# Loops written out, indices read from the block list itself, empty blocks' scatters unordered

## What was changed

All loops (over the middle batches and over the middle blocks, on each engine) are written out. The gather and the scatter take their indices from a column of `slot_tok`; the copies into `gather_tok` and `scatter_tok` are gone. There are two sets of 128 pad rows, and the last part's pads go to one or the other by the block's parity. `other_landed` is now worked out so that the 16 for the block before is added only where that block is of another expert and this one isn't empty. The core of the diff, leaving out hunks that rename variables, raise counts, drop unused buffers, or write out ScalarE's loop in the same way:

```diff
@@ -53,6 +53,7 @@
 
 PARTS = [(0, full_after(2), 2), (full_after(2), full_after(3), 3), (full_after(3), BLOCKS, 4)]
 ROW = N + E
+PADS = 2 * P
 GATHERS = 4
 PEELED = 14
 SPLIT_FROM = (0, 4, 6, 9)
@@ -286,9 +285,8 @@
 
         def batches(eng, step):
 
-            step(0, True, False)
-            with eng.Fori(1, NB - 1) as b:
-                step(b, False, False)
+            for b in range(NB - 1):
+                step(b, b == 0, False)
             return step(NB - 1, False, True)
 
         def split_tiles(j):
@@ -325,9 +323,11 @@
             sp.dma_start(wg_sb[:], wg).then_inc(wg_loaded, 16)
 
             sp.wait_ge(zeros_ready, 1)
-            sp.dma_start(xn_dram[TOKENS:TOKENS + P, 0:N], zero_rows).then_inc(pads_stored, 16)
-            sp.dma_start(xn_dram[TOKENS:TOKENS + P, N:ROW], zero_rows[:, 0:E]).then_inc(pads_stored, 16)
-            sp.dma_start(out[TOKENS:TOKENS + P, :], zero_rows).then_inc(pads_stored, 16)
+            pads = slice(TOKENS, TOKENS + PADS)
+            zeros = zero_rows.unsqueeze(1).broadcast_to([P, 2, N])
+            sp.dma_start(xn_dram[pads, 0:N].rearrange("(u p) n -> p u n", p=P), zeros).then_inc(pads_stored, 16)
+            sp.dma_start(xn_dram[pads, N:ROW].rearrange("(u p) n -> p u n", p=P), zeros[:, :, 0:E]).then_inc(pads_stored, 16)
+            sp.dma_start(out[pads, :].rearrange("(u p) n -> p u n", p=P), zeros).then_inc(pads_stored, 16)
 
             def load_w13(k):
                 sp.dma_start(w13_raw[k][:], w13[:, k, :, :].rearrange("p e f -> p (e f)")).then_inc(w13_loaded[k], 16)
@@ -581,16 +581,22 @@
             def take_blocks(part):
                 lo, hi, _ = PARTS[part]
                 dve.wait_ge(slots_done, part + 1)
-                nc.vector.tensor_scalar(slot_tok[:, lo:hi], ps_slot[:, lo:hi], pad_row[:, 0:1], None, ALU.add)
+                if part < len(PARTS) - 1:
+                    nc.vector.tensor_scalar(slot_tok[:, lo:hi], ps_slot[:, lo:hi], pad_row[:, 0:1], None, ALU.add)
+                else:
+                    then(nc.vector.tensor_scalar(sel[:, lo:hi], ps_slot[:, lo:hi], pad_row[:, 0:1], None, ALU.add))
+                    then(nc.vector.scalar_tensor_tensor(pad_shift[:, lo:hi], sel[:, lo:hi], float(TOKENS), pad_shift[:, lo:hi],
+                                                        ALU.is_ge, ALU.mult))
+                    nc.vector.tensor_tensor(slot_tok[:, lo:hi], sel[:, lo:hi], pad_shift[:, lo:hi], ALU.add)
                 then(nc.vector.tensor_copy(code[:, lo:hi], ps_blk[:, lo:hi]))
                 nc.vector.tensor_scalar(blk_e[:, lo:hi], code[:, lo:hi], 1.0, -1.0, ALU.max, ALU.add).then_inc(slots_ready, 1)
 
                 later, sooner = slice(lo + 1, hi), slice(lo, hi - 1)
-                then(nc.vector.tensor_tensor(same[:, later], code[:, later], code[:, sooner], ALU.is_equal))
-                then(nc.vector.scalar_tensor_tensor(same[:, later], code[:, later], 1.0, same[:, later], ALU.min, ALU.mult))
+                then(nc.vector.tensor_tensor(other[:, later], code[:, later], code[:, sooner], ALU.not_equal))
+                then(nc.vector.scalar_tensor_tensor(other[:, later], code[:, later], 1.0, other[:, later], ALU.min, ALU.mult))
                 if lo > 0:
-                    nc.vector.tensor_copy(other_landed[:, lo:lo + 1], all_before[:, lo:lo + 1])
-                nc.vector.scalar_tensor_tensor(other_landed[:, later], same[:, later], -16.0, all_before[:, later],
+                    nc.vector.tensor_scalar(other_landed[:, lo:lo + 1], before_those[:, lo:lo + 1], 16.0, None, ALU.add)
+                nc.vector.scalar_tensor_tensor(other_landed[:, later], other[:, later], 16.0, before_those[:, later],
                                                ALU.mult, ALU.add).then_inc(order_ready, 1)
                 dve.wait_ge(slots_ready, part + 1)
 
@@ -749,7 +755,10 @@
                 elif s == 12:
                     take_blocks(2)
 
-            for s in range(PEELED):
+            for s in range(BLOCKS - 1):
+                if s == PEELED:
+                    for h in range(2):
+                        w2_low(h)
                 e = expert_of(s)
                 if s > 0:
                     turn_g(s - 1)
@@ -762,14 +771,6 @@
                 for k in split:
                     w13_low(k, 1)
                 under_project(s)
-            for h in range(2):
-                w2_low(h)
-            with dve.Fori(PEELED, BLOCKS - GATHERS, GATHERS) as s:
-                for u in range(GATHERS):
-                    e = expert_of(s + u)
-                    turn_g(s + u - 1)
-                    gated(s + u, (PEELED + u) % GATHERS, e)
-                    turn_low(s + u + 1, (PEELED + u + 1) % 2)
             last = BLOCKS - 1
             e = expert_of(last)
             turn_g(last - 1)
@@ -987,9 +984,11 @@
             nc.gpsimd.iota(col_p_i[:], [[1, 1]], base=0, channel_multiplier=1).then_inc(const_pool, 1)
             nc.gpsimd.memset(neg_half[:], -0.5).then_inc(const_pool, 1)
             nc.gpsimd.memset(zero_rows, 0.0).then_inc(zeros_ready, 1)
-            nc.gpsimd.iota(all_before[:, 1:BLOCKS], [[16, BLOCKS // 2], [0, 2]], base=16, channel_multiplier=0,
+            nc.gpsimd.iota(before_those[:, 1:BLOCKS], [[16, BLOCKS // 2], [0, 2]], base=0, channel_multiplier=0,
                            allow_small_or_imprecise_dtypes=True).then_inc(const_pool, 1)
-            pool.wait_ge(const_pool, 6)
+            nc.gpsimd.iota(pad_shift[:], [[0, (BLOCKS + 1) // 2], [P, 2]], base=0, channel_multiplier=0,
+                           allow_small_or_imprecise_dtypes=True).then_inc(const_pool, 1)
+            pool.wait_ge(const_pool, 7)
 
             def normalise_probs(b, i):
                 pool.wait_ge(rinv_ready, T * b + i + 1)
@@ -1075,30 +1074,24 @@
             def gather(j, buf, rows, first=False):
                 if not first:
                     pool.wait_ge(g_ready, j - GATHERS + 1)
-                    own_wait()
-                nc.gpsimd.tensor_copy(gather_tok[:, buf:buf + 1], slot_tok[:, bass.ds(j, 1)]).then_inc(gather_tok_ready, 1)
-                pool.wait_ge(gather_tok_ready, j + 1)
                 own_wait()
                 nc.gpsimd.indirect_dma_start(xg[:, buf, :], None, xn_dram[0:rows, :],
-                                             bass.IndirectOffsetOnAxis(ap=gather_tok[:, buf:buf + 1], axis=0)
+                                             bass.IndirectOffsetOnAxis(ap=slot_tok[:, j:j + 1], axis=0)
                                              ).then_inc(xg_loaded[buf], 16)
 
             def scatter(j, par, rows):
 
-                few = isinstance(j, int) and j < 3
-                if not few or j == 2:
+                if j > 2:
+                    others = pool.value_load(other_landed[0:1, j:j + 1], min_val=16, max_val=16 * BLOCKS)
+                pool.wait_ge(y_ready, j + 1)
+                if j > 1:
                     pool.wait_ge(y_added[par], 8 * (j - par))
-                if not few:
-                    others = pool.value_load(other_landed[0:1, bass.ds(j, 1)], min_val=16, max_val=16 * BLOCKS)
-                nc.gpsimd.tensor_copy(scatter_tok[:, par:par + 1], slot_tok[:, bass.ds(j, 1)]).then_inc(scatter_tok_ready, 1)
-                pool.wait_ge(scatter_tok_ready, j + 1)
-                pool.wait_ge(y_ready, j + 1)
-                if not few:
+                if j > 2:
                     pool.wait_ge(y_added[1 - par], others)
                 elif j > 0:
                     pool.wait_ge(y_added[1 - par], 16)
                 own_wait()
-                nc.gpsimd.indirect_dma_start(out[0:rows, :], bass.IndirectOffsetOnAxis(ap=scatter_tok[:, par:par + 1], axis=0),
+                nc.gpsimd.indirect_dma_start(out[0:rows, :], bass.IndirectOffsetOnAxis(ap=slot_tok[:, j:j + 1], axis=0),
                                              y_sb[:, par, :], None, compute_op=ALU.add).then_inc(y_added[par], 16)
 
             def rows_there(part):
@@ -1114,7 +1107,7 @@
                 if batches_in < NB:
                     return batches_in * L
                 pool.wait_ge(pads_stored, 48)
-                return TOKENS + P
+                return TOKENS + PADS
 
             def both(j, u, rows):
                 gather(j + GATHERS, u % GATHERS, rows)
@@ -1122,13 +1115,8 @@
 
             def run(lo, hi, rows):
 
-                peeled = (hi - lo) % GATHERS if hi - lo >= 2 * GATHERS else hi - lo
-                for j in range(lo, lo + peeled):
+                for j in range(lo, hi):
                     both(j, j, rows)
-                if lo + peeled < hi:
-                    with pool.Fori(lo + peeled, hi - GATHERS + 1, GATHERS) as j:
-                        for u in range(GATHERS):
-                            both(j + u, lo + peeled + u, rows)
 
             for t in range(T):
                 xT_low(0, t)
@@ -1422,19 +1410,16 @@
             hidden(0, 0, e)
             turn(1, 1)
             pe.wait_ge(x2_ready, NB * T)
-            for s in range(1, PEELED):
```

(40 more changed lines are left out.)

## What the kernel has to compute

```python
# x (4, 512, 512), ctx (4, 512, 256), all float32
q, k = ctx @ Wq.T + bq, ctx @ Wk.T + bk                     # (4, 512, 128)
x = x + tanh(g_xattn) * (layernorm(x) @ softmax(q @ k.T).T)
h = layernorm(x).reshape(2048, 512)
p = sigmoid(h @ Wg.T)                                       # (2048, 8)
w = top-2 by p + bias, with p of the two divided by their sum, 0 elsewhere
g = silu(h @ W1[e].T) * (h @ W3[e].T) * w[:, e]             # e = 0..7, width 256
x = x + tanh(g_ffn) * sum_e g @ W2[e].T
```

## Baseline

| | before |
|---|---|
| median of 3 runs (lowest to highest) | 364.31 us (364.03 to 367.64) |
| profiled execution, its own time | 366.22 us |
| its span in the trace | 364.5 us |
| PE busy | 328.2 us, 90% |
| PEld busy | 238.2 us, 65% |
| DVE busy | 192.5 us, 53% |
| ACT busy | 149.0 us, 41% |
| POOL busy | 199.4 us, 55% |
| mean granted TensorE clock | 0.951 |

### One profiled run, no edit

One profiled execution on the slowest core, in us unless ns is written; L12 is line 12 of the kernel. 1 busy time (PEld: TensorE's weight loads), 2 busy tenths in 40 slices (PEclk: granted clock), 3 DMA queues, 4 the chain that ended last, 5 costly groups with the idle time before them and its releaser, 6 DMA issues.

```text
span 364.5 us, 6294 instructions
## 1 busy us (share of the span) xinstructions
PE 328.2 (90%) x1566; PEld 238.2 (65%) x1567; DVE 192.5 (53%) x499; ACT 149.0 (41%) x266; POOL 199.4 (55%) x290
## 2 busy tenths in 40 slices
PE   4779999799979989999999998999999999999920
PEld 2254867566767855576766676778777777777710
DVE  2367656995698446866499338333443333443300
ACT  1675754545442264655472542332233232332210
POOL 1636752764354362687657467655565666664331
PEclk9999999989696969999999999999999999999985
DMA  6999469219901735154453653665556656665423
GB/s 203 386 408 431 160 182 367 86 58 304 418 27 61 240 111 172 34 127 87 86 109 62 116 92 85 116 118 85 99 107 116 97 105 108 108 109 110 57 33 54
DMA packets 21763, 53.17 MB, mean 146 GB/s; under 512 B 3728, under 2 KB 3760, under 8 KB 20848
## 3 DMA queue, kind: packets, MB, share of 16 engines
q0 software_dynamic: 8800, 20.64, 31.8%
q1 hardware_dynamic: 12944, 32.31, 24.3%
HBM read 33.74 MB, written 19.21 MB: 145 GB/s over the span
## 4 chain that ended last, share of the span: by engine, by line
PE 47%; DMA 20%; DVE 13%; issue 7%; POOL 5%; ACT 3%; POOLq 1%; SPq 1%; DVEq 1%; ACTq 0%
PE ps_e L1345 19%; DMA out<-plain_ops,scatter_tok 16%; PE ps_a L1241 4%; PE ps_e L1241 4%; PE ps_a L1370 4%; PE ps_t L1249 3%; PE ps_a L1373 2%; DMA rows_sb<-x_rows 2%; DVE hots L555 2%; DMA xT_sb<-x_cols 2%; PE ps_e L1159 2%; PE ps_e L1170 2%; PE ps_a L1365 2%; PE ps_e L1355 2%; POOL probs_xg L1082 1%
## 5 line engine op out<-in xcount | busy, mean ns | idle before, releaser
L1101 POOL DMA_INDIRECT out<-plain_ops,scatter_tok x39 | 63.8, 1635 | 53.2 <-DMA out<-plain_ops,scatter_tok 33.7
L684 DVE SCALAR_TENSOR_TENSOR plain_ops<-plain_ops,probs_xg,ps_e 128x256 f32<-128x256 f32 x39 | 18.7, 479 | 82.0 <-ACT plain_ops L935 79.7
L1082 POOL DMA_INDIRECT probs_xg<-xn_dram,gather_tok x39 | 43.4, 1112 | 32.7 <-POOL gather_tok L1079 28.8
L935 ACT ACTIVATE plain_ops<-ps_e 128x256 f32<-128x256 f32 x39 | 14.9, 383 | 83.2 <-PE ps_e L1345 83.2
L941 ACT COPY plain_ops<-ps_a 128x512 f32<-128x512 f32 x39 | 22.9, 587 | 46.5 <-PE ps_a L1375 26.1
L1345 PE MATMUL ps_e<-w,split_ops 128*128 x137 | 38.3, 395 | 0.0
L1345 PE MATMUL ps_e<-w_hi,split_ops 128*128 x78 | 37.0, 483 | 0.0
L1241 PE MATMUL ps_a<-split_ops 128*128 128x512 f32 x96 | 32.2, 479 | 5.1 <-ACT split_ops L806 2.6
L1345 PE MATMUL ps_e<-split_ops 128*128 x136 | 35.3, 338 | 0.0
L1079 POOL COPY gather_tok<-slot_tok 128x1 int32 (+1 forms) x39 | 32.2, 825 | 4.5 <-DVE blk_e L586 4.4
L1241 PEld LDWEIGHTS ps_a<-split_ops 128*128 128x128 f32 x96 | 20.4, 219 | 14.9 <-issue 4.8
(11 more groups left out here) (176 smaller groups left out, 687.1 us busy)
## 6 DMA issues: line engine op xcount, KB each, us to landing
w<-w SPq DMA_DIRECT2D x5, 2048.0 KB, 12.8
rows_sb<-x_rows SPq DMA_DIRECT2D x8, 512.0 KB, 4.6
xT_sb<-x_cols SPq DMA_DIRECT2D x4, 1024.0 KB, 7.4
out<-rows_sb SPq DMA_DIRECT2D x8, 512.0 KB, 3.0
xn_dram<-rows_sb SPq DMA_DIRECT2D x8, 512.0 KB, 4.8
plain_ops<-ctx_cols SPq DMA_DIRECT2D x4, 512.0 KB, 6.8
w<-w SPq DMA_DIRECT2D x2, 1024.0 KB, 9.6
probs_xg<-xn_dram,gather_tok POOLq DMA_INDIRECT x39, 3.6
```

The source lines that it names most:

```text
L1082: nc.gpsimd.indirect_dma_start(xg[:, buf, :], None, xn_dram[0:rows, :], bass.IndirectOffsetOnAxis(ap=gather_tok[:, buf:buf + 1], axis=0)). ...
L1101: nc.gpsimd.indirect_dma_start(out[0:rows, :], bass.IndirectOffsetOnAxis(ap=scatter_tok[:, par:par + 1], axis=0), y_sb[:, par, :], None, c ...
```

## Measured

Change in run time: -3.2%.

The changed kernel takes 354.34 us in the median (352.89 to 354.79, four executions), against 365.64 us for the kernel before (364.03 to 367.64). The ratio is 0.968, with a 95% interval from 0.962 to 0.975: 11.3 us less.

A forecast was written before the change was run, and what follows sets the result against it. TensorE was taken to bound the steady part and scatters the end; the last scatter near 350.5 instead of 358.6 us, plus 5.9 us, gave 356.4 us, 8.1 less, with a range from 353.0 to 360.0.

The forecast's parts named there:

- the main mechanism: End of the kernel: empty blocks' scatters go without the one before, so the queue behind y should be gone; 8.1 us less.
- a term put at half a microsecond: Loop seams: writing out the loops may give half a microsecond.
- The sum for the end: Last y copied 349.6 to 350.2, scatter near 350.5 instead of 358.6, span ends 5.9 us on at 356.4: 8.1 less.
- were no block empty, scatters 5.2 us apart would still catch up 4.8 us: End of the kernel, with no empty block: scatters 5.2 us apart would still catch up by some 4.8 us.
- Some three at the end should be empty: Last of 39 blocks: 32 would hold all picks, eight experts add about half each, leaving some three empty.
- two were enough to free the last scatter: End of the block list: two empty blocks are enough for the forecast gain.
- The copies dropped from GpSimd: Two index copies fewer per block; GpSimd keeps issues of 1.11 and 1.64 us, well under TensorE's 4.2 a block.
- Written-out loops may give half a microsecond at their seams: Loop seams: a gain of perhaps half a microsecond, which twice the pad stores may take back.
- The rival, stalls in fetching the longer programs: TensorE stalls some 0.4 us in each of thirty blocks, ending at 369 us; slower by over 1% had chance 0.05.
- The larger pad stores: Loading stage: twice the pad stores may take back the half microsecond from the written-out loops.

## Afterwards

### Why the prediction was right in its time, and where its steps missed

The forecast was 356.4 us (353.0 to 360.0) for a kernel that took 354.34, from 365.64. The direction and the main mechanism held. The sum was 8.1 us and the change gave 11.3: the end of the kernel was sized about right, and a term put at half a microsecond was worth several. In steps, the new rule took the kernel from 366.23 to 359.17 us, writing out the two middle attention batches on top of it to 354.55, and all the rest to 354.34. That 356.4 lies only 2.1 us off is in part luck, since the sum starts from the span of the profile (364.5 us) and not from that execution's own time (366.22); from the latter it gives 358.1.

**The main cause, shown: scatters of empty blocks no longer wait for each other.** The prediction said that the kernel ended in a queue of scatters, each held until the one before had landed, and that freeing the empty blocks' scatters would let the last one go right behind its `y`. With only the new rule and the second set of pad rows put into the kernel before, it took 359.17 us instead of 366.23: 7.1 of the 11.3 us. With only the old rule put back into the changed kernel, it took 358.81 us instead of 354.34. The two differ (7.1 and 4.5), and the traces show most of the difference: in the kernel before, the scatters were late already ahead of the empty blocks. The scatter of block 32, the last filled one, started 3.1 us behind the start of its `y` copy (325.26 against 322.12), and only 1.4 us in the changed kernel with the old rule (316.39 against 314.97). From the start of that copy to the last scatter it is 36.5 us in the kernel before, 34.4 in the changed kernel with the old rule, and 29.1 with the new rule in either. So under the old rule the rest of the change shortened the end by 2.1 us. How much of that is the index copies and how much the loops over the blocks was not tried.

**The sum for the end, mis-sized by about one us.** Forecast were 8.1 us, with the last scatter 0.9 us after its copy starts and 5.9 us to the end of the span. The rule alone gave 7.1. In the changed kernel's trace the scatter goes 1.4 us after the copy starts, and the end comes 6.2 us after the scatter; both are a few tenths more than was put in. The prediction also said that, were no block empty, scatters 5.2 us apart would still catch up 4.8 us. No run has such a list; the nearest, the changed kernel with the old rule, had them 5.3 to 5.9 us apart and caught up the 2.1 us above.

**"Some three at the end should be empty": wrong.** It assumed that eight experts each leave half a block. Only four experts are chosen at all, 33 blocks are filled and six are empty. By the prediction's own sum two were enough to free the last scatter, so the forecast didn't hang on it (no run has another number). But it is why the queue was so long: six waits of 5.3 to 5.9 us in a row against 5.03 us of TensorE's work a block.

**The copies dropped from GpSimd: no gain of their own.** The prediction named them beside the rule as what clears the queue. With both copies put back and all else as changed, the kernel took 354.62 us against 354.34. GpSimd's work per block was under TensorE's 5.03 us with them too: in that kernel's trace its scatters come 4.65 us apart where they catch up. The copies only made scatters late in the middle, and once the waits are gone at the end this is caught up.

**"Written-out loops may give half a microsecond at their seams": the step that failed most.** They gave 1 to 5 us, from the loop over the two middle attention batches. With the rule, the loops over the blocks and the copies in place, writing out those batches alone took the kernel from 359.17 to 354.55 us. Putting the batch loop alone back into the changed kernel cost less: 355.17 and, run again, 357.72 us, against 354.34. Of 14 executions with the new rule and the batches written out, 12 took 355.33 us or less; of 14 with the batch loop, 3. The loops over the blocks gave nothing where the batches were written out: 354.55 with them in against 354.34. In the steady part a block takes 5.03 us in both.

The gain is not a seam's branch time, as far as the traces show. Where the time goes is one place of the last batches, near 109 us: TensorE needs an operand that VectorE splits off behind its one-hots (comparisons that mark the place of each pick in the block list). In three of four traces with the batch loop VectorE came to it at 108.9 to 109.2 us, TensorE stood still for 1.3 to 2.5 us in the middle of a group of products, and the clock granted from 110 to 120 us was 0.66, so that the next 24 products took 7.1 us (kernel before) and 8.1 (with the rule alone) instead of 5.7. In none of four traces without the loop was VectorE that late (105.1 to 106.8 us), and there the clock was 1.00. In the traces of 359.86 and 355.10 us, which differ in this loop alone, TensorE is 0.14 us apart ahead of that place and 5.0 behind it, and the spans differ by 4.9.

Why VectorE is late differs. With the rule alone, four of its eight one-hots fell beside a subtraction of 128x512 elements on GpSimd, where one takes 1.3 us and not 0.34, and they took 6.02 us instead of 4.08. In the kernel before it had waited 2.15 us for a product of TensorE, and two small operations took about a microsecond each beside GpSimd's subtraction. The fourth trace with the loop, an execution of 353.65 us, had no such wait. So the loop doesn't force it; it moves the engines against each other so that it happens more often. Why it does, which engine's loop does it, and what made the clock fall there were not isolated.

On that sharing the Trainium skill (GPSIMD Engine Reference, section "Key points") says that GpSimd shares its SBUF interfaces with VectorE and contends with VectorE instructions that have two SBUF inputs or run in a two-port mode. By that, the trace agrees: in the kernel before, an add of two tiles in SBUF (the engines' on-chip memory) took VectorE 0.94 us beside GpSimd's subtraction (0.17 without), while a reduction of one tile there took its usual 0.21.

**The rival, stalls in fetching the longer programs, didn't come.** Instruction DMA rose from 0.22 to 0.34 MB, and TensorE's blocks stayed 5.03 us apart. The larger pad stores took 8.8 us to land instead of 7.0 early on. TensorE's second batch of projections started 1.1 us later (26.18 against 25.04). The stores are hardly the cause: with the same stores, and the batch loop put back, the projections started at 24.74 in an execution of 353.65 us. In the changed kernel's trace TensorE ran at 1.2 GHz just before (granted clock 0.51 from 19.6 to 23.1 us, against 1.00 in the kernel before). What this costs in the end was not tried.

The order that still has to stay is that of two blocks which may hold the same token. The Trainium skill (DMA: Bandwidth & Descriptors, section "Rules for kernel authors") tells that an accumulating DMA reads its destination and writes it later, so another write to the same bytes in between is lost unless it waits for the earlier DMA's semaphore. No run here shows that loss. The two sets of pad rows are what makes the neighbours' bytes differ, so that the wait may go.

### What to carry to other kernels

A wait that orders two accumulating stores costs a landing (4.4 to 5 us here) plus some 0.9 us until the next is issued, so look for pairs that can't touch the same data, padding above all, and give the padding places of its own. Count from the data how many work items are empty, not from an average. Where a loop is written out, compare the start of each stage before crediting the loop's branches: here a shift of 0.9 us in GpSimd's start came with a wait of TensorE and a lower clock after it, and with 4.9 us in the span.

### What the runs showed of the hardware

- Operations of VectorE and GpSimd slow each other, small ones too: a 128x128 one-hot took 0.34 us alone and 1.3 to 1.5 beside GpSimd's subtraction, and in the kernel before an add of 128x8 took 0.94 us and the next fused operation 1.09 us while GpSimd's subtraction ran (100.54 to 103.09); in the kernel after both took 0.17. A reduction in the same stretch kept its 0.21. The other way round, a GpSimd scale of 128x2 took 1.32 us beside VectorE's 128x1024 one-hots, and 0.27 without. The kernel before:

```profile
100.54 2.55 POOL L1005 TENSOR_TENSOR split_ops<-xT_sb,split_ops 128x512 fp32r<-128x512 f32 x2
...
100.91 0.94 DVE L534 TENSOR_TENSOR carry<-carry,msum 128x8 fp32r<-128x8 f32 x1
101.78 0.21 DVE L535 TENSOR_REDUCE rank<-pick_r 128x8 f32<-128x64 f32 x1
102.02 1.09 DVE L536 SCALAR_TENSOR_TENSOR pos<-exp_id,rank 128x8 int32<-128x8 f32 x1
```

- The mean granted clock differs between kernels whose products are the same: 0.945 to 0.962 over 18 executions of the kernel before, 0.955 to 0.966 over four with only the new rule, 0.968 to 0.982 over four of the changed one. It is part of the time that is won: 24 equal products took 8.13 us at a granted clock of 0.68 and 5.72 at 1.00.
